# A post-norm attention and mixture-of-experts layer: the shared expert's lag, the token shares and the early groups' sums rearranged

**Profile.** How to read it: one execution, slowest core, us unless ns; L and a number is a source line. 1 busy time by engine, 2 the same in 40 slices (tenths; PEclk the granted TensorE clock), 3 DMA queues, 4 the chain that set the end, 5 groups by cost and what they waited for, 6 DMA issues and landing times.

```text
span 554.9 us, 13730 instructions
## 1 busy us (share of the span) xinstructions
PE 436.7 (79%) x4871; PEld 283.6 (51%) x4871; DVE 364.1 (66%) x783; ACT 331.6 (60%) x624; POOL 325.6 (59%) x433
## 2 busy tenths in 40 slices
PE   5999999999999999998456586679799998986000
PEld 2444555555555545444234364467688887875000
DVE  3658888878787888876256655456466666663392
ACT  1148887888878888874157466236466665554053
POOL 5322677473747675733765655666457765566492
PEclk9999999999999999999669878989899999999555
DMA  3224545445455555301111141119311111000732
GB/s 90 75 67 127 152 121 145 126 126 139 113 140 153 134 150 140 80 25 35 38 44 40 45 121 39 49 43 269 86 39 36 40 37 32 25 26 23 264 115 76
DMA packets 63109, 50.25 MB, mean 91 GB/s; under 512 B 7338, under 2 KB 54580, under 8 KB 63044
## 3 DMA queue, kind: packets, MB, share of 16 engines
q1 hardware_dynamic: 58500, 40.91, 26.0%
q0 software_dynamic: 4544, 8.47, 4.7%
HBM read 24.96 MB, written 22.95 MB: 86 GB/s over the span
## 4 chain that ended last, share of the span: by engine, by line
issue 21%; PE 17%; DVE 4%; DMA 4%; ACT 1%; SPq 1%; POOL 1%; another core or an unknown queue 1%; ACTq 0%; POOLq 0%; DVEq 0%
PE y_ps L1588 3%; DMA rows_in<-slots 3%; PE y_ps L1587 3%; PE h_ps L1568 3%; PE h_ps L1569 2%; PE y_ps L1589 2%; PE h_ps L1570 2%; DVE stats L1741 1%; PE t_ps L1557 1%; DVE x_all L1738 1%; DVE var_eps L1746 1%; SPq L1451 1%; DMA rows<-results 1%; POOL results L1484 1%; PE y_ps L1582 1%
## 5 line engine op out<-in xcount | busy, mean ns | idle before, releaser
L553 DVE TENSOR_REDUCE row_max<-s_ps 128x2 f32<-128x512 f32 x256 | 164.8, 683 | 46.2 <-PE s_ps L684 44.2
L413 ACT ACTIVATE probs<-ring_ps 128x1024 f32<-128x1024 f32 x128 | 130.8, 1023 | 47.0 <-PE ring_ps L702 46.6
L1484 POOL DMA_INDIRECT results<-gated,rows_in x78 | 87.2, 1118 | 54.3 <-ACT gated L1646 37.4
L684 PE MATMUL s_ps<-qk_stack 24*128 24x256 f16 x512 | 83.4, 270 | 7.8 <-DVE row_max L553 2.6
L1638 ACT ACTIVATE hid<-h_ps,bias 128x256 f32<-128x256 f32 x156 | 61.2, 478 | 45.2 <-PE h_ps L1570 24.4
L1335 POOL DMA_INDIRECT slots<-rows,slot_at x64 | 64.7, 1011 | 39.1 <-DMA slots<-rows,slot_at 23.1
L702 PE MATMUL ring_ps<-qk_stack 26*128 26x256 f16 x512 | 83.0, 271 | 0.0
L720 PE MATMUL av_ps<-probs,v_aug 128*32 128x256 f32 x1024 | 68.5, 385 | 0.0
L684 PEld LDWEIGHTS s_ps<-qk_stack 24*128 24x128 f16 x512 | 33.9, 92 | 62.2 <-issue 32.5
L1730 DVE TENSOR_SCALAR hid<-hid 128x1024 f16<-128x1024 f32 x39 | 28.6, 733 | 52.0 <-ACT hid L1638 38.8
L1588 PE MATMUL y_ps<-w,hid 128*128 x312 | 60.7, 223 | 1.4 <-issue 1.2
(11 more groups left out here) (209 smaller groups left out, 988.7 us busy)
## 6 DMA issues: line engine op xcount, KB each, us to landing
qk_stack<-qk_rows SPq DMA_DIRECT2D x64, 96.0 KB
slots<-empty_row SPq DMA_DIRECT2D x13, 390.0 KB, 5.6
qk_rows<-qk_parts SPq DMA_DIRECT2D x16, 256.0 KB, 2.6
rows<-results SPq DMA_DIRECT2D x8, 512.0 KB, 6.9
rows_in<-slots SPq DMA_DIRECT2D x3, 1300.0 KB
w_stage<-in_w_fc SPq DMA_DIRECT2D x9, 256.0 KB, 3.3
w_stage<-in_w_proj SPq DMA_DIRECT2D x9, 256.0 KB, 3.8
x_t<-in_x_t SPq DMA_DIRECT2D x16, 128.0 KB, 2.2
```

The costliest lines, as they stand in the source:

```text
L413: nc.scalar.activation(probs[:, n % PROBS], ring(key), ACT.Exp, scale=SCORE_SCALE).then_inc(ring_emptied, 1)
L553: nc.vector.tensor_reduce(row_max[:, h], s1_ps[:, h % 2], AX_X, ALU.max, negate=True).then_inc(max_done, 1)
L684: mm = nc.tensor.matmul(s1_ps[:, h % 2, t], band_of(q_stack, b, h, TERM_ROWS)[:, t * P:(t + 1) * P], band_of(k_stack, b, h, TERM_ROWS), st ...
L1484: nc.gpsimd.indirect_dma_start(out=a["results"][:, :], out_offset=bass.IndirectOffsetOnAxis(ap=rows_in[:, 2 * n + half, DEST:DEST + 1].bit ...
```

**Old kernel.**

- median of 3 runs: 565.71 us (563.0 to 571.27)
- profiled execution: 556.68 us, span 554.9 us
- TensorE, VectorE, ScalarE, GpSimd busy: 79%, 66%, 60%, 59% of the span
- last matmuls of the shared expert's second layer (L1534): 288.3 to 358.4 us of the span
- transposes of the expert blocks (L1557): 358.7 to 496.3 us
- scatters of results (L1484): 374.3 to 514.4 us
- TensorE busy in 335 to 340, 350 to 355, 360 to 365 and 365 to 370 us: 2.06, 1.70, 3.24 and 3.27 of 5 us
- TensorE busy in 420 to 440 us: 9.90 and 9.99 of 10 us

**Reference program.**

```python
def _L0_ffn_ref(x, Wfc_s, bfc_s, Wproj_s, bproj_s, Wr, Wfc, bfc, Wproj, bproj):
    ...
    shared = new_gelu(xf @ Wfc_s + bfc_s) @ Wproj_s + bproj_s
    logits = xf @ Wr
    probs = jax.nn.softmax(logits, axis=-1)
    topk_p, topk_i = jax.lax.top_k(probs, TOP_K)
    topk_p = topk_p / jnp.sum(topk_p, axis=-1, keepdims=True)
    gate = gate.at[jnp.arange(N)[:, None], topk_i].add(topk_p)
    for e in range(N_EXPERTS):
        h = new_gelu(xf @ Wfc[e] + bfc[e]) @ Wproj[e] + bproj[e]
        routed = routed + h * gate[:, e:e + 1]
    return (shared + routed).reshape(Bb, Tt, C)
x = _layernorm(x + _L0_attn_ref(x, ...), axis=-1)
x = _layernorm(x + _L0_ffn_ref(x, ...), axis=-1)
```

**Modification.** SHARES moves from 16 and 16 token tiles to 24 and 8, so three quarters of the scatters belong to the first share; GpSimd pauses for landings after 8 scatters in place of 5. The shared expert's second layer follows six units behind the first, over a ring of 12 hidden halves in place of 8 (the further four live in the buffer `gated`, which is free then). Its sums are taken for a group of four tiles at once, and the routing of the second share is cut into smaller steps between VectorE's remainders. Most of the expert biases are copied among the blocks. The results of the first six groups are loaded as soon as the first 31 blocks are scattered; VectorE sums their two parts itself, before the last two groups, which GpSimd still sums.

```diff
-SHARES = ((0, 16), (16, 32))
+SHARES = ((0, 24), (24, 32))
-PAUSE_EVERY = 5
-FIRST_TILES = 48
+PAUSE_EVERY = 8
+FIRST_TILES = 66
+EARLY_BLOCKS = TOP * SHARES[0][1] // 2 + EXPERTS - 1
+EARLY_GROUPS = SHARES[0][1] // GROUP
...
+        UNIT_RING, SHARED_LAG, COUNT_UNIT = 12, 6, 10
...
             for buf in range(RING):
+                sp.wait_ge(sent[buf], 32 * times_sent(buf, EARLY_BLOCKS))
+            for g in range(EARLY_GROUPS):
+                load_results(g)
+            for buf in range(RING):
                 sp.wait_ge(sent[buf], 32 * times_sent(buf, SLOT_BLOCKS))
-            for g in range(GROUPS):
+            for g in range(EARLY_GROUPS, GROUPS):
                 load_results(g)
...
-            sum_experts(0)
-            for g in range(GROUPS):
+            for g in range(EARLY_GROUPS):
+                invert_root(g)
+            sum_experts(EARLY_GROUPS)
+            for g in range(EARLY_GROUPS, GROUPS):
...
-                g, k, to = j // GROUP, j % GROUP, y_ps[:, j % 2, 0:D]
+                g, k = j // GROUP, j % GROUP
+                to = y_ps[:, g % 2, k * D:(k + 1) * D]
                 pe.wait_ge(hidden_low, CHUNKS * (g + 1))
-                if j >= 2:
-                    pe.wait_ge(added, j - 1)
+                if g >= 2 and k == 0:
+                    pe.wait_ge(added, g - 1)
...
+            for i in range(UNITS + SHARED_LAG):
+                if i < UNITS:
+                    shared_fc(i)
...
+                if i >= SHARED_LAG:
+                    shared_proj(i - SHARED_LAG)
...
-            def add(j):
-                dve.wait_ge(projected, j + 1)
-                nc.vector.scalar_tensor_tensor(out=x1_all[:, j:j + 1], in0=y_ps[:, j % 2:j % 2 + 1, 0:D], scalar=1.0 / W_UNIT,
-                                               in1=x1_all[:, j:j + 1], op0=ALU.mult, op1=ALU.add).then_inc(added, 1)
+            def add(g):
+                dve.wait_ge(projected, GROUP * (g + 1))
+                total = x1_all[:, g * GROUP:(g + 1) * GROUP].rearrange("p t d -> p (t d)")
+                nc.vector.scalar_tensor_tensor(out=total, in0=y_ps[:, g % 2], scalar=1.0 / W_UNIT, in1=total, op0=ALU.mult,
+                                               op1=ALU.add).then_inc(added, 1)
...
+            def sum_early(g):
+                dve.wait_ge(results_in[g], 16)
+                nc.vector.tensor_tensor(parts_of(g)[:, :, 0], parts_of(g)[:, :, 0], parts_of(g)[:, :, 1], ALU.add)\
+                  .then_inc(early_made, 1)
...
             for n in range(SLOT_BLOCKS + FC_LAG):
                 if n < SLOT_BLOCKS:
                     take_slots(n)
+                if n % 8 == 4 and n + 12 < SLOT_BLOCKS:
+                    copy_biases(n + 12)
                 if n >= FC_LAG:
                     halve(n - FC_LAG)
             for g in range(GROUPS):
+                if g < EARLY_GROUPS:
+                    sum_early(g)
                 find_moments(g)
```

More of the change, by code:

```diff
@@ L1385, in share_route_and_normalise @@
         gated = sb("gated", [P, RING, 2, D])
-        passed = gated[0:1].rearrange("p n h d -> p (n h d)")[:, 0:TABLE_LEN * SETS * EXPERTS].rearrange("p (n l) -> p n l", l=SETS * EXPERTS)
+        gated_halves = gated[:].rearrange("p n h d -> p (n h d)").bitcast(F16)
+        late_rows = rows_in[0:1, 2 * FULL_BLOCKS:SLOT_TILES].rearrange("p n r -> p (n r)")
+        passed = late_rows[:, 0:TABLE_LEN * SETS * EXPERTS].rearrange("p (n l) -> p n l", l=SETS * EXPERTS)
         expert_f = sb("expert_f", [1, TABLE_LEN])
@@ L1410, in unit_half @@
         def unit_half(i, part):
-            return hid16[:, (i % 8 * 2 + part) * HIDDEN:(i % 8 * 2 + part + 1) * HIDDEN]
+            slot = i % UNIT_RING * 2 + part
+            home = hid16 if slot < 16 else gated_halves
+            return home[:, slot % 16 * HIDDEN:(slot % 16 + 1) * HIDDEN]
         def block_cols(n):
@@ L1434, in share_route_and_normalise @@
         results_in = [sem(f"results_in{g}") for g in range(GROUPS)]
-        half_made, both_made, totals, scale2_done, shifts_made, normed, out_written = (
-            sem("half_made"), sem("both_made"), sem("totals"), sem("scale2_done"), sem("shifts_made"), sem("normed"),
+        early_made, half_made, both_made, totals, scale2_done, shifts_made, normed, out_written = (
+            sem("early_made"), sem("half_made"), sem("both_made"), sem("totals"), sem("scale2_done"), sem("shifts_made"), sem("normed"),
             sem("out_written"))
@@ L1465, in _ @@
             sp.wait_ge(a["rows_placed"][1], 16 * TOP * (TOKEN_TILES - SHARES[0][1]))
+            sp.wait_ge(table_made, 1)
             for lo in range(FULL, SLOT_TILES, LOAD):
@@ L1509, in _, with shared_fc @@
             table = {}
-            def shared_fc(g, c):
-                i, tiles = g * CHUNKS + c, slice(g * GROUP, (g + 1) * GROUP)
+            def shared_fc(i):
+                g, c = i // CHUNKS, i % CHUNKS
+                tiles = slice(g * GROUP, (g + 1) * GROUP)
                 lo, hi = FC + c * P, FC + (c + 1) * P
@@ L1576, in proj @@
                 if n < 2:
-                    pe.wait_ge(added, TOKEN_TILES + n - 1)
+                    pe.wait_ge(added, GROUPS + n - 1)
                 else:
@@ L1593, in _ @@
             pe.wait_ge(a["weights_low"], 2 * ALL + 2)
[L1594 to L1602, removed]
+            for i in range(UNITS + SHARED_LAG):
+                if i < UNITS:
+                    shared_fc(i)
+                if i == 1:
+                    pe.wait_ge(turned_taken, 1)
+                    group_logits(nc, pe, a, logit_ps, LAST_GROUP).then_inc(logits_ready, 1)
+                if i >= SHARED_LAG:
+                    shared_proj(i - SHARED_LAG)
+                if i == COUNT_UNIT:
                     pe.wait_ge(logits_taken, 1)
                     share_counts(nc, pe, a, LAST_SHARE, ahead_ps, total_ps).then_inc(counts_ready, 1)
-            for k in range(GROUP):
-                shared_proj(LAST_GROUP * GROUP + k)
             pe.wait_ge(counts_taken, 1)
@@ L1626, in shared_unit @@
                                      bias=b_units[:, SHARED, i % CHUNKS:i % CHUNKS + 1]).then_inc(activated, 1)
-                if i >= 8:
-                    act.wait_ge(projected, GROUP * (i // CHUNKS - 1))
+                if i >= UNIT_RING:
+                    act.wait_ge(projected, GROUP * (i // CHUNKS - 2))
                 act.wait_ge(activated, i + 1)
@@ L1663, in _ @@
               .then_inc(logits_taken, 1)
-            for i in range(2, 6):
+            for i in range(2, COUNT_UNIT - 1):
                 shared_unit(i)
             share_gap(nc, act, a, LAST_SHARE)
-            shared_unit(6)
-            shared_unit(7)
+            shared_unit(COUNT_UNIT - 1)
+            shared_unit(COUNT_UNIT)
             act.wait_ge(counts_ready, 1)
             take_share_counts(nc, a, LAST_SHARE, ahead_ps, total_ps).then_inc(counts_taken, 1)
-            for i in range(8, UNITS):
+            for i in range(COUNT_UNIT + 1, UNITS):
                 shared_unit(i)
@@ L1687, in shared_low @@
                 dve.wait_ge(hidden_high, i + 1)
-                if i >= 8:
-                    dve.wait_ge(projected, GROUP * (i // CHUNKS - 1))
+                if i >= UNIT_RING:
+                    dve.wait_ge(projected, GROUP * (i // CHUNKS - 2))
                 nc.vector.scalar_tensor_tensor(out=unit_half(i, 1), in0=hid[:, unit_cols(i)], scalar=X_UNIT, in1=unit_half(i, 0),
                                                op0=ALU.mult, op1=ALU.subtract).then_inc(hidden_low, 1)
-            def add(j):
-                dve.wait_ge(projected, j + 1)
-                nc.vector.scalar_tensor_tensor(out=x1_all[:, j:j + 1], in0=y_ps[:, j % 2:j % 2 + 1, 0:D], scalar=1.0 / W_UNIT,
-                                               in1=x1_all[:, j:j + 1], op0=ALU.mult, op1=ALU.add).then_inc(added, 1)
+            def add(g):
[3 more added lines that the diff above has]
+                                               op1=ALU.add).then_inc(added, 1)
             def make_table():
@@ L1733, in halve @@
                   .then_inc(hidden_low, 1)
+            def sum_early(g):
+                dve.wait_ge(results_in[g], 16)
+                nc.vector.tensor_tensor(parts_of(g)[:, :, 0], parts_of(g)[:, :, 0], parts_of(g)[:, :, 1], ALU.add)\
+                  .then_inc(early_made, 1)
             def find_moments(g):
                 total = x1_all[:, g * GROUP:(g + 1) * GROUP]
-                dve.wait_ge(both_made, g + 1)
+                if g < EARLY_GROUPS:
+                    dve.wait_ge(early_made, g + 1)
+                else:
+                    dve.wait_ge(both_made, g - EARLY_GROUPS + 1)
                 nc.vector.tensor_tensor(total, total, parts_of(g)[:, :, 0], ALU.add).then_inc(totals, 1)
@@ L1756, in _ @@
             shared_low(1)
+            shared_low(2)
             dve.wait_ge(logits_taken, 1)
-            router.pick(LAST_SHARE, 0)
-            shared_low(2)
-            router.pick(LAST_SHARE, 1)
```

(56 more changed lines are left out.)

**Effect.** Change in run time: -3.4%.

The changed kernel takes 545.38 us (median of ten, 542.09 to 553.78) against 563.47 us before (ten, 558.53 to 571.27). The ratio is 0.9658, with a 95% interval of 0.961 to 0.9705: about 3.4%, or 19 us, faster. Some executions show a lower granted clock and take about 10 us more; ratios leave them out, so they can differ from the quotient of the medians.

What follows compares the result with a forecast made beforehand. The prediction took three stretches after attention to carry the change: shared expert, blocks' start gated by scatters, and tail. 13 + 6 + 9 - 4 = 24 us off the median of 565.7 gave 541 us, range 531 to 553.

Steps and rivals of the forecast that it cites:

- three gains and a cost: Blocks' earlier start 13 us, gaps among blocks 6, tail 9, less 4 for routing and bias copies: 24 us.
- The tail: After the last remainder near 508 us: six groups to 529, two late groups to 535; gives back about 9 us.
- The blocks' start: Expert blocks after the shared expert: with the first load landing by about 345 us, they start some 13 us sooner.
- The step: Scatters before the blocks: 48 at 1.45 us take some 70 us; first load leaves near 340, lands by about 345.
- The shared expert: Stretch after attention: lag of six, group sums and cut routing remove most waits; end near 340 us, from 358.4.
- The pause: GpSimd's scatters: fewer pauses (23.1 us before) bring each scatter from about 1.7 us to an estimated 1.45.
- The gaps among the blocks: TensorE around 360 to 370 us: 17 ready blocks instead of 9 mostly close the gaps, about 6 us.
- The cost in attention: Inside attention: larger routing operations, 24 tiles instead of 16 and logits wanted two groups later, cost about 3 us.
- bias copies between the blocks: Among the expert blocks: copying biases there costs about 1 us.
- The path to the other side: Scatters at 1.7 us or more, bias copies holding up blocks, attention ending later: about 568 us; chance of slower 0.02.

Runs made afterwards that it cites:

- second run: The changed kernel unaltered, run again on a second chip: 542.81 us, ratio 0.9708 (0.9596 to 0.982) to the kernel before.

**Why the prediction was right, and where its terms were wrong.**

The forecast was 541 us with a range of 531 to 553, and the changed kernel takes 545.38 us, 3.4% less than before. It was 24 us in three gains and a cost; about 19 us were measured, and the terms came out differently; that the sum still came this near is in part luck. Set against the trace of the kernel before, one trace of the changed kernel is 11.1 us shorter: 0.5 us from an earlier start of the expert blocks, 3.7 us among the blocks and 6.9 us in the tail. A second one is 18.5 us shorter, with 6.1, 4.7 and 7.7 us.

**The tail is the main cause, and its term was right.** The forecast was that normalising six groups while the last results are still on their way gives back about 9 us. From the last matmul to the end, the traces show 44.8 us in the kernel before, 47.1 in the same kernel with a longer pause between scatters and 45.9 in the changed kernel without early groups; in the eight traces with early groups it is 36.6 to 38.6, on average 37.5. That is 8.4 us less than the mean of the three, and the two sets do not overlap. Put into the kernel before alone, the early groups gave 549.79 us against 560.08 (ratio 0.9823, 0.9758 to 0.9888): more than half of the gain. Whether the earlier loads give it or the sums that VectorE takes over from GpSimd was not separated. The forecast let VectorE run through the six groups; it stood idle for 5.6 us before 515.12 us, because the first group's root stands behind all scatters in GpSimd's order. It had begun 4 us sooner than forecast, with the blocks' end, so the last shift came at 534.67 us, where the forecast had 535: two errors that cancelled.

**The blocks' start was the term that failed: 13 us forecast, 0.5 to 6 measured.** The step was that 48 scatters at 1.45 us each let the first load leave near 340 us and land by 345. The scatters took 1.63 us each up to the first load ((347.7 less 269.3) / 48), and the load left at 347.7 us, in a second run at 343.5. The rows of before pointed there: the 32 scatters ahead of the load took 1.78 us each ((321.9 less 264.8) / 32), not 1.7, and with pauses after 8 scatters in place of 5 the 23.1 us of pauses shrink by three eighths, 0.14 us for each of the 64 scatters and not the 0.25 from 1.7 to 1.45. The rows did not land in 5 us either: the sure blocks have twice the tiles of before, and 32 of them, 2,080 KB, came in one load beside a traffic of 322 GB/s in all; at that rate they alone take 6.6 us, and TensorE got on at 358.6. The blocks' first layer began at 360.6 us, and at 355.0 in the second run, against 361.1. The Trainium skill, page "DMA: Bandwidth & Descriptors", section "Specifications", gives about 358 GB/s as the limit of a core's HBM. The 322 GB/s seen here lie below it, and no run shows that this limit held the load up.

**The shared expert became shorter, but it is not what the blocks wait for.** The forecast had it end near 340 us in place of 358.4; in the two traces of the changed kernel it ended at 351.3 and 347.3, and with the old pause of 5 scatters at 340.7. Its length fell from 82.2 to 70.6 us, and to 59.3 with the old pause. What follows it is GpSimd's scattering, 64 scatters from 269.3 to 369.4 us, and both splits of the tokens run into that. With 24 and 8 tiles and the pause after 5, TensorE waited 20.4 us for the first share's rows. With 16 and 16 the blocks began 28 us sooner than before and then waited 41.7 us for the second share's, and the kernel took 555.63 us, where the early groups alone took 549.79.

**The pause was taken for a plain gain and is a trade.** The forecast knew only its use for the scatters. In the kernel before, the pause after 8 alone lengthened the shared expert by 13 us and the time to 568.57 us (ratio 1.0175, 1.0091 to 1.0258). This length differs between runs: with the old shared expert, three traces with the pause after 5 have 82.2, 91.2 and 80.3 us, two with the pause after 8 have 95.4 and 97.5. In the changed kernel it lengthened the shared expert by 11 us as well, but there TensorE had a wait of 20.4 us to spend, and the earlier first load was worth some 5 us: 542.81 against 547.97 us, measured side by side with four runs each, with ratios whose intervals overlap.

**The gaps among the blocks: 6 us forecast, 4 to 5 measured, cause not shown.** The stretch of the blocks went from 149.0 to 145.3 and 144.3 us, and the wait of 3.4 us for the second share's rows in mid-stretch is gone. But with other splits and pauses the stretch lies anywhere from 141.4 to 149.1 us, the one with the wait of 41.7 us aside, so it can't be put down to 17 ready blocks in place of nine.

**The cost in attention was oversized.** The forecast gave 3 us for larger routing operations. The shared expert's first matmul lies at 276.1 to 279.3 us in the five traces with 16 and 16 tiles and at 276.9 to 281.4 in five with 24 and 8, on average 277.6 and 279.4: under 2 us, less than runs differ. The 1 us for bias copies between the blocks was not measured by itself.

Together: some 8 to 10 us of the 19 are the tail. The other 9 or so came only with the new shares, the shorter shared expert and the longer pause together: with the pause after 5, the early groups gave a ratio of 0.9823 alone, 0.9891 with the new shares, 0.9917 with the new shared expert, and 0.9787 with both. The ratios of parts overlap in their intervals, so how the 9 us split among the three stays open. Nor do the parts simply add. Without the early groups, the fastest of four runs of the changed kernel took 557.45 us, 12 above 545.38. With the early groups and the pause after 8, but with shares of 16 and 16 or with the old shared expert, the time was 562.9 us and 562.77 at the least: there the shared expert took 95.6 and 97.5 us, and the tail's gain was lost in it. The path to the other side that the forecast named, 568 us, needed scatters that stay at 1.7 us or more and a VectorE that holds up the blocks by its bias copies; the 1.63 us came near the first half, and the second was not seen, since the blocks' stretch did not grow.

**What to carry to other kernels.**

When a stage is shortened, look at the producer of the next stage's data first: here the shared expert shrank by up to 27 us, and the time moved only where the scatters let it. A prefetch split in two shares has to be sized so that neither its first nor its last part ends after the work that hides it; with the pause after 5, 24 and 8 tiles cost 20.4 us of waiting and 16 and 16 cost 41.7. Work that waits for a whole set of results can gain when part of the set is known to be complete earlier: here 10 us, put in alone. A small reply (here GpSimd's root) that stands behind a long queue of its engine holds up whoever needs it, here VectorE for 5.6 us; putting it ahead was not tried.

**What the runs showed of the hardware that was not expected.**

Letting eight scatters go between pauses in place of five shortens all 64 only from 108 to 99 us (264.8 to 372.9 and 266.3 to 365.6), yet the shared expert beside them takes 11 to 13 us longer, in both kernels: 82.2 to 95.4, and 59.3 to 70.6 us. The time appears as idle time of TensorE's weight loads, ScalarE and VectorE that the profile assigns to no instruction: 18.7, 14.1 and 13.0 us in the kernel before with the pause after 8, and 7.7, 2.9 and 3.3 with the pause after 5. It is not the longer pause's alone: two more kernels with the old shared expert and the pause after 5 have 12.0 and 17.6 us on the weight loads.

What holds the engines up was not found; the traffic itself did not grow (44 GB/s in the kernel before with either pause, from 280 to 300 us). But the traces show when it ends. In five traces of kernels with the pause after 8, eight waits of ScalarE in the shared expert are over 4 us long and marked "remote", that is, ended by nothing that the profile can name. Seven of them end within 0.4 us of the scatter with which GpSimd goes on after a pause, when the scatters in flight have landed. In the kernel before with the pause after 8, VectorE goes on at the same time (start, us, engine, line, operation; idle time before it and what ended it):

```profile
318.83 0.96 POOL L1335 DMA_INDIRECT slots<-rows,slot_at  x1 [1.59 <-DMA slots<-rows,slot_at]
318.83 0.29 DVE L1695 SCALAR_TENSOR_TENSOR x_all<-y_ps,x_all 128x128 f32<-128x128 f32 x1 [5.41 <-remote]
318.88 0.69 ACT L1625 ACTIVATE hid<-h_ps,b_units 128x512 f32<-128x512 f32 x1 [4.33 <-remote]
```

That the scatters in flight hold the engines up is a guess from this, not shown. With the pause after 8 the new shared expert took 70.6 and 70.4 us, but 95.6 with shares of 16 and 16 tiles, where it had been the shortest of all with the pause after 5 (55.3); why the longer pause costs 40 us there and 11 here stays open too.
